# Two chained attention blocks: normalised x through PSUM, a new order at the image boundary, and half-width GpSimd adds

**Trace summary.** The page is one execution under the profiler, slowest core; times in us unless marked ns, Lnnn a source line. Parts: engine busy times, 40 slices in busy tenths (PEclk is TensorE's granted clock), DMA queues, the critical chain, the costliest instruction groups (busy, mean ns, idle before and its releaser), DMA issues.

```text
span 4099.1 us, 58960 instructions
## 1 busy us (share of the span) xinstructions
PE 3936.3 (96%) x21312; PEld 2421.9 (59%) x21312; DVE 2750.6 (67%) x2971; ACT 1678.8 (41%) x2050; POOL 2267.8 (55%) x1034
## 2 busy tenths in 40 slices
PE   7999999999999999999999999999999999999999
PEld 5656556565565556656566565665655656565564
DVE  6766757767677676776767657476675757757464
ACT  3434524445344453444534435243452524525242
POOL 2745636556375572754737546374563736637275
PEclk9999999999999999999999999999999999999999
DMA  2012020120100201102111110101101011020101
GB/s 87 22 37 63 27 63 22 32 68 27 56 28 26 73 27 50 34 21 70 44 60 34 36 63 26 62 21 47 52 26 62 21 54 47 24 75 21 47 14 36
DMA packets 124315, 174.83 MB, mean 43 GB/s; under 512 B 8448, under 2 KB 74112, under 8 KB 123648
## 3 DMA queue, kind: packets, MB, share of 16 engines
q1 hardware_dynamic: 124032, 170.88, 13.1%
HBM read 137.29 MB, written 33.55 MB: 42 GB/s over the span
## 4 chain that ended last, share of the span: by engine, by line
PE 83%; DVE 11%; issue 3%; ACT 1%; DMA 0%; POOL 0%; DVEq 0%; POOLq 0%; SPq 0%; ACTq 0%
PE max_ps L325 18%; PE scores_ps L413 16%; PE scores_ps L399 16%; PE scores_ps L440 11%; PE max_ps L343 7%; PE max_ps L356 5%; PE scores_ps L402 5%; DVE half_max L743 4%; DVE xn L720 3%; DVE scores_ps L755 2%; PE scores_ps L424 2%; PE max_ps L373 1%; PE scores_ps L450 1%; PE scores_ps L343 1%; DVE wqk L668 0%
## 5 line engine op out<-in xcount | busy, mean ns | idle before, releaser
L927 POOL TENSOR_TENSOR e_sum<-e_sum,e 128x1024 f32<-128x1024 f32 x768 | 1880.2, 2448 | 66.4
L594 ACT ACTIVATE e<-scores_ps 128x1024 f32<-128x1024 f32 x1024 | 1050.3, 1026 | 669.7 <-PE scores_ps L402 605.8
L743 DVE TENSOR_REDUCE half_max<-max_ps 128x2 f32<-128x1024 f32 x1024 | 1204.6, 1221 | 78.3 <-PE max_ps L356 65.5
L924 POOL TENSOR_TENSOR e_sum<-e 128x1024 f32<-128x1024 f32 x128 | 311.2, 2431 | 1319.4 <-ACT e L594 1319.4
L413 PE MATMUL scores_ps<-e,v 128*64 128x512 f32 x4096 | 901.5, 592 | 0.0
L325 PE MATMUL max_ps<-xn,wqk 128*128 128x512 f32 x3048 | 751.8, 405 | 59.9 <-DVE xn L720 53.8
L325 PEld LDWEIGHTS max_ps<-xn,wqk 128*128 128x128 f32 x3048 | 584.3, 195 | 186.8 <-issue 59.0
L413 PEld LDWEIGHTS scores_ps<-e,v 128*64 128x64 f32 x4096 | 293.1, 137 | 581.0 <-issue 565.5
L399 PE MATMUL scores_ps<-q_high_t,k_high_t 64*128 64x512 f32 x2048 | 456.6, 432 | 40.2 <-issue 20.6
L356 PE MATMUL max_ps<-k_high_t,q_high_t 64*128 64x512 f32 x2048 | 422.9, 397 | 39.8 <-DVE half_max L743 26.3
L755 DVE RECIPROCAL scores_ps<-scores_ps 128x512 f32<-128x512 f32 x128 | 429.5, 3355 | 21.7 <-PE scores_ps L424 21.7
(11 more groups left out here) (80 smaller groups left out, 3294.0 us busy)
## 6 DMA issues: line engine op xcount, KB each, us to landing
w_raw<-in_wqk SPq DMA_DIRECT2D x128, 256.0 KB, 2.7
x_in<-middle SPq DMA_DIRECT2D x64, 512.0 KB, 4.2
x_in<-in_x SPq DMA_DIRECT2D x56, 512.0 KB, 4.3
x_res<-in_x SPq DMA_DIRECT2D x64, 256.0 KB, 3.0
middle<-y_out SPq DMA_DIRECT2D x64, 256.0 KB, 2.5
x_res<-middle SPq DMA_DIRECT2D x64, 256.0 KB, 3.2
out<-y_out SPq DMA_DIRECT2D x64, 256.0 KB, 2.1
heads_out<-in_x SPq DMA_DIRECT2D x4, 512.0 KB, 5.1
```

Of the source, the lines that this page charges most:

```text
L594: nc.scalar.activation(e[:, jt, :, :], scores_ps[:, score_banks(jt):score_banks(jt) + 2, :], ACT.Exp)\
L743: nc.vector.tensor_reduce(half_max[:, it, :, half], max_ps[:, bank:bank + 2, :], AX_X, ALU.max, negate=True)\
L924: nc.gpsimd.tensor_tensor(total, e[:, 0, :, :], e[:, 1, :, :], ALU.add).then_inc(sum_done.sem, 1)
L927: nc.gpsimd.tensor_tensor(total, total, e[:, jt, :, :], ALU.add).then_inc(sum_done.sem, 1)
```

**Starting point.**

| | before |
|---|---|
| median of 3 runs | 4101.84 us (4101.08 to 4104.84) |
| profiled execution, its own time | 4101.24 us |
| its span | 4099.1 us |
| TensorE busy | 3936.3 us, 96% |
| VectorE busy | 2750.6 us, 67% |
| GpSimd busy | 2267.8 us, 55% |
| ScalarE busy | 1678.8 us, 41% |
| mean granted clock of TensorE | 0.989 |

**Reference program.**

```python
x = group_norm(x, gamma, beta).reshape(B, C, T).transpose(0, 2, 1)
q, k, v = x @ wq.T + bq, x @ wk.T + bk, x @ wv.T + bv        # split into 8 heads of 64
probs = softmax(einsum('bhid,bhjd->bhij', q * scale, k))
ctx = einsum('bhij,bhjd->bhid', probs, v)
out = layer_norm(ctx @ wo.T + bo) + residual                 # layer 0; layer 1 has no layer norm
```

**Change tried.**

- Normalised x no longer goes back to its SBUF tile: ScalarE writes it to two PSUM banks (x_bank), and both splits read it there. It takes banks that the unit has finished with; new waits guard them.
- The two x tiles of unit 6 are split by VectorE ahead of the context's scaling. On ScalarE the x work stands ahead of the weight split.
- The first q tile of the next image waits for each chunk of x by itself, not for all four.
- The weight split that stood in unit 5 moves to the end of unit 4 (W_IN).
- The banks of the projected tiles are taken in another order, and the group statistics use bank 1.
- BOUNDARY gives a new order for the output tiles (o), value tiles (v) and turned tokens (t), for TensorE and VectorE.
- GpSimd adds exponentials one head at a time: two additions of 512 columns for each one of 1024.

```diff
@@ -40,13 +40,19 @@
     (("q", 9), ("k", 5, 0)),
 )
 
-TILE_BANKS = (0, 1, 3)
-TURN_BANK = 2
+TILE_BANKS = (3, 0, 1)
+TURN_BANK, STAT_BANK = 2, 1
 
 VALUE_BANK, SUM_BANK = 0, 1
 STATS_IN = ((0, 1), (2, 3), (), (), (), (), (), ())
 MEANS_IN, VARS_IN, COEF_IN = 2, 3, 4
 X_IN = ((), (), (), (), (), (0, 1), (2, 3), ())
+
+W_IN = (((4,), ()), ((5,), ()), ((6,), ()), ((7,), ()), ((8,), (9,)), ((), ()), ((10,), ()), ((11,), ()))
+
+BOUNDARY = (("o", 0), ("o", 1), ("v", 0), ("o", 2), ("t", 0), ("o", 3), ("t", 1), ("v", 1),
+            ("o", 4), ("t", 2), ("o", 5), ("t", 3), ("v", 2), ("o", 6), ("t", 4), ("o", 7), ("t", 5), ("v", 3),
+            ("t", 6), ("v", 4), ("t", 7), ("v", 5), ("v", 6), ("v", 7))
 
 
 def q_slot(u):
@@ -196,6 +202,10 @@
         def max_banks(m):
             return 2 * ((m + 1) % 2)
 
+        def x_bank(ct):
+
+            return (max_ps[:, 0:2, :] if ct % 2 else scores_ps[:, 2:4, :]).rearrange("p c t -> p (c t)")
+
         def v_bank(jt):
             return (3, 0, 1)[jt % 3]
 
@@ -218,7 +228,7 @@
 
             def load_stats(layer, b, source, img, ct):
                 if ct < 2:
-                    sp.wait_ge(x_low.sem, x_low.at(layer, b, CT))
+                    sp.wait_ge(x_norm.sem, x_norm.at(layer, b, CT))
                 else:
                     sp.wait_ge(bn_done.sem, bn_done.at(layer, b + 1, ct - 1))
                 sp.dma_start(x_in[:, ct % 2, :], source[img, columns_of(ct), :]).then_inc(x_loaded[ct % 2].sem, 16)
@@ -227,7 +237,7 @@
                 if ct < 2:
                     sp.wait_ge(bn_done.sem, bn_done.at(layer, b + 1, ct + 3))
                 else:
-                    sp.wait_ge(x_low.sem, x_low.at(layer, b + 1, ct - 1))
+                    sp.wait_ge(x_norm.sem, x_norm.at(layer, b + 1, ct - 1))
                 sp.dma_start(x_in[:, ct % 2, :], source[img, columns_of(ct), :]).then_inc(x_loaded[ct % 2].sem, 16)
 
             def load_res(layer, b, n):
@@ -256,10 +266,11 @@
                 final = last and layer == LAYERS - 1
                 source, nxt = ((middle, 0) if last else ((x, middle)[layer], b + 1))
                 for u in range(UNITS):
-                    if u + 4 < 2 * PAIRS or not final:
-                        if last and not final and 0 < u <= CT:
-                            sp.wait_ge(wv_low, 1 + u)
-                        load_w(layer, b, u + 4, last)
+                    for i in W_IN[u][0] + W_IN[u][1]:
+                        if i < 2 * PAIRS or not final:
+                            if last and not final and 0 < u <= CT:
+                                sp.wait_ge(wv_low, 1 + u)
+                            load_w(layer, b, i, last)
                     if final:
                         continue
                     if last and u < CT:
@@ -311,16 +322,18 @@
         def _(pe):
             def group_means(layer, b):
                 pe.wait_ge(bn_done.sem, bn_done.at(layer, b, CT))
-                pe.matmul(max_ps[:, 3, 0:CT * PARTS], group_mean, part_means, start=True, stop=True)\
+                pe.matmul(max_ps[:, STAT_BANK, 0:CT * PARTS], group_mean, part_means, start=True, stop=True)\
                     .then_inc(gn_mean_acc.sem, 1)
 
             def group_vars(layer, b):
                 pe.wait_ge(gn_step.sem, gn_step.at(layer, b, 4))
-                pe.matmul(max_ps[:, 3, 0:CT * PARTS], group_mean, g_exp[:, :], start=True, stop=True)\
+                pe.matmul(max_ps[:, STAT_BANK, 0:CT * PARTS], group_mean, g_exp[:, :], start=True, stop=True)\
                     .then_inc(gn_var_acc.sem, 1)
 
-            def project(dst, which, pair, half, chunks, ready):
+            def project(dst, which, pair, half, chunks, ready, parts=None):
                 for kt in chunks:
+                    if parts:
+                        pe.wait_ge(x_low.sem, x_low.at(*parts, kt + 1))
                     for n, (w_part, x_part) in enumerate(((0, 0), (0, 1), (1, 0))):
                         mm = pe.matmul(dst, wqk[:, pair % 2, which, w_part, columns_of(kt)],
                                        xn[:, x_part, kt, columns_of(half, HALF)],
@@ -333,9 +346,9 @@
                     pe.wait_ge(w_low.sem, w_low.at(layer, b, 2 * pair + 1))
                 project(dst, 1, pair, half, chunks, k_acc)
 
-            def q_tile(layer, b, u, dst):
+            def q_tile(layer, b, u, dst, parts=None):
                 pe.wait_ge(w_low.sem, w_low.at(layer, b, 2 * (u // 2) + 2))
-                project(dst, 0, u // 2, u % 2, range(CT), q_acc)
+                project(dst, 0, u // 2, u % 2, range(CT), q_acc, parts)
 
             def v_tile(layer, b, jt, dst):
                 for kt in range(CT):
@@ -357,9 +370,9 @@
                                    k_high_t[OWN[head], u // 2 % 2, columns_of(half, HALF)], start=True, stop=True)
                 mm.then_inc(max_acc.sem, 1)
 
-            def tiles_read(layer, b, later, u, first):
-
-                last_of = {kind: what for kind, *what in TILES[u][first:]}
+            def tiles_read(layer, b, later, u, some):
+
+                last_of = {kind: what for kind, *what in TILES[u][some]}
                 for kind, what in last_of.items():
                     owner = later if what[0] >= (UNITS if kind == "q" else PAIRS) else (layer, b)
                     if kind == "q":
...
@@ -389,6 +402,8 @@
                             pe.wait_ge(ln_done.sem, ln_done.at(1, 0, 0))
                 else:
                     pe.wait_ge(exp_done.sem, exp_done.at(layer, b, KT * u + jt - 1))
+                    if jt == 1 and later:
+                        pe.wait_ge(x_low.sem, x_low.at(*later, X_IN[u - 1][-1] + 1))
                     if jt == 1 and u == 0:
                         if layer == 0:
                             pe.wait_ge(y_done.sem, y_done.at(0, b, 0))
@@ -452,12 +467,10 @@
 
             def next_v(layer, b, jt):
                 if jt == 0:
-                    pass
+                    pe.wait_ge(q_low.sem, q_low.at(layer, b, 2))
                 elif jt == 1:
-                    pe.wait_ge(q_low.sem, q_low.at(layer, b, 2))
-                elif jt == 2:
                     pe.wait_ge(k_low.sem, k_low.at(layer, b, 3))
-                else:
+                elif jt > 2:
                     pe.wait_ge(v_done.sem, v_done.at(layer, b, jt - 2))
                 if jt == 0 and layer:
                     pe.wait_ge(wv_low, 1 + CT)
@@ -470,13 +483,13 @@
                     follows = (layer, b, u + 1) if u + 1 < UNITS else (*later, 0)
                     more = u + 1 < UNITS or not final
                     for jt in range(KT):
-                        score_pair(layer, b, u, jt)
+                        score_pair(layer, b, u, jt, later if u and X_IN[u - 1] and not final else None)
                         if more:
                             if u == 0 and jt < 2:
                                 pe.wait_ge(v_done.sem, v_done.at(layer, b, KT - 1 + jt))
                             elif jt < 2 and (u < UNITS - 1 or not final):
-                                tiles_read(layer, b, later, u - 1, (2, 0)[jt])
-                                if jt == 0 and not final and u - 1 in (MEANS_IN, VARS_IN):
+                                tiles_read(layer, b, later, u - 1, (slice(0, 1), slice(1, None))[jt])
+                                if jt == 1 and not final and u - 1 in (MEANS_IN, VARS_IN):
                                     pe.wait_ge(gn_step.sem, gn_step.at(*later, 1 if u - 1 == MEANS_IN else 5))
                             max_pair(*follows, jt)
                     if u:
@@ -495,23 +508,20 @@
                             continue
                         owner = later if ahead else (layer, b)
                         dst = max_ps[:, TILE_BANKS[i], :]
-                        if ahead:
-                            pe.wait_ge(x_low.sem, x_low.at(*owner, CT))
                         if kind == "q":
-                            q_tile(*owner, what[0] % UNITS, dst)
+                            q_tile(*owner, what[0] % UNITS, dst, owner if ahead and what[0] == UNITS else None)
                         else:
                             pair, half = what
                             k_tile(*owner, pair % PAIRS, half, dst)
                 sums(layer, b, UNITS - 1)
-                for n in range(OUT_TILES + 1):
-                    if n < OUT_TILES:
-                        if n == 0:
-                            pe.wait_ge(wo_loaded, 16 * (layer + 1))
+                pe.wait_ge(wo_loaded, 16 * (layer + 1))
+                for what, n in BOUNDARY:
+                    if what == "o":
                         out_tile(layer, b, n)
-                    if n and not final:
-                        next_v(*later, n - 1)
-                    if n and layer == 0:
-                        token_turn(b, n - 1)
+                    elif what == "v" and not final:
+                        next_v(*later, n)
+                    elif what == "t" and layer == 0:
+                        token_turn(b, n)
 
```

(98 more changed lines are left out.)

**Effect.** Change in run time: -4.0%.

The changed kernel takes 3939.04 us (3937.54 to 3940.8, 4 runs) where the kernel before takes 4101.46 us (4098.11 to 4104.84, 4 runs, the same chip): ratio 0.9604, 95% interval 0.9587 to 0.9621.

What follows compares the result with a forecast made beforehand. TensorE, busy 3936.3 of 4099.1 us, was taken as the bound, so only shorter waits count. Terms 51 + 22 + 20 + 40 = 133 us, less 15 to 20 given back, left about 115: 3985 us, range 3945 to 4045.

Steps and rivals of the forecast that it cites:

- Long subtractions stand behind a GpSimd add: VectorE's low-part subtractions of x, 2842 ns, seem to wait behind a 2448 ns GpSimd add; from PSUM 1.2 to 1.4 us.
- 51 us of x waits: First tile projected for the next image waits 53.8 us for x's low parts; with x in PSUM 51 us go.
- 22 us of waits for row maxima: The same long subtractions make row maxima late, 26.3 us of TensorE waits, of which 22 go.
- 15 to 20 us given back: Cost of extra GpSimd instructions, delaying unit 5 exponentials, and of output tiles following closer on VectorE's token work at the boundary.
- Some 20 us at the layer-0 boundary: TensorE waits 20.8 us for the last turned token; three value tiles behind that turn remove some 20 us.
- Some 40 us given back by the clock: Granted clock is 0.50 after an x wait; its mean of 0.989 is worth 45 us, some 40 come back.

**Why the prediction was right in direction and too small.**

The forecast was 3985 us, within 3945 to 4045; the kernel took 3939.0 us instead of 4101.5. The miss of 46 us has three steps behind it, 48 us in all: some 17 us were given back for GpSimd and the boundary that nothing took, the new order at the boundary was put at 20 us and is worth 32.5, and the banks were put at nothing and are worth 18.2. The place of x in PSUM was also taken for the cause of the x gain, where it is one of two causes that can stand in for each other.

**Main cause.** In the kernel before, TensorE waited in each of 15 images 3.5 us or more for the low parts of the next image's x, and behind each of these waits its granted clock stood at 0.50 for a stretch. VectorE came to those parts late, behind the scaling of the context and a weight split, and took 2842 ns for each in the mean. The change makes them early in two ways, and each one nearly suffices. With x kept in SBUF and full-width GpSimd adds, so that only the order, the waits and the banks were new, the kernel took 3937.6 us, all of the gain, although a subtraction took 2115 ns. With x through PSUM, but the order of units 5 and 6 and the wait for all of x as before, it took 3958.1 us, with a subtraction of 1214 ns. With neither (x in SBUF, late in unit 6, TensorE waiting for all four tiles, a subtraction 2917 ns) it took 4043.5 us. That is 105.9 us more than with x early, of a gain of 162. The gains of the two do not add. Between 4043.5 and the 4099.9 us of the kernel before on that chip lie 56 us, of which the boundary makes 32.5 and the banks 18.2; if these add, some 6 us are left for the weight split that was in unit 5, which no run put back with x late.

**Long subtractions stand behind a GpSimd add, and from PSUM they take 1.2 to 1.4 us: right in size.** They took 1219 and 1220 ns, where it was 2842 ns in the mean and 3367 in the median; a full-width GpSimd add took 2448 ns. The Trainium skill, "SBUF — State Buffer", section "Who interferes with whom", says that a VectorE instruction with two SBUF inputs contends with a GpSimd instruction that reads SBUF, and that one with at most one SBUF input does not (outside the two-port modes). The traces agree: with one input in PSUM no subtraction took over 1.23 us, whether GpSimd added 512 or 1024 columns. But as the account of the gain it was incomplete. I gave PSUM the whole x wait, and the order within the units nothing, though a few rows of the timeline show 4 us of scaling and up to 1.9 us of weight split ahead of x.

**51 us of x waits and 22 us of waits for row maxima: right in sum.** They went from 53.8 to 0.4 and from 26.3 to 6.5 us. But they are not two independent terms. With x late in SBUF, TensorE waiting for all of it and the weight split out of unit 5, the row maxima's waits were 7.0 us and those for x 72.1, together 79.1 where the kernel before had 80.1: it seems that time not lost early in unit 6 is lost at its end.

**15 to 20 us given back: this step failed.** GpSimd did need more time: its additions kept it busy 17.9 us a unit where it was 17.1, close to the 18 that I had put. (An addition of 1024 columns took 2448 ns; the two of 512 took 1303 ns each and overlap a little.) ScalarE's exponentials waited longer for them too, 24.9 us against 9.4, but TensorE did not wait for those exponentials any more than before (0.7 us in both), and its one wait for the sums grew from 3.3 to 4.3 us. With full-width adds the changed kernel took 3937.4 us against 3939.0, less than chips differ by, so the half-width adds bring nothing. Nor did the boundary take anything back. A cost on an engine with idle time was charged to the end.

**A term left out: the banks.** Those of the projected tiles were passed over. Before, the last projected tile of a unit lay in a bank that the first row-max product needs; in the new order it lies in one that the second product needs, which comes a whole score later. The two waits of 6.9 and 6.5 us are gone. Putting the banks back with their waits, and the wait for all of x, which cost nothing there, took 18.2 us.

**Some 20 us at the layer-0 boundary: too small.** The old order put back alone cost 32.5 us. The wait itself was sized well (24.9 us with the old order, 4.9 with the new). Missing was what lies in TensorE's busy time: with the same products it was busy 10.8 us longer in the eight boundaries. That this is transpositions waiting for their token in the weight load (24.3 us against 9.7) is in part argued: where the load waited 0.4 us or more, the step from a value tile to its transposition took 3.3 us instead of 2.8, but no run shows that this is all of it.

**Some 40 us given back by the clock: right.** The mean granted clock went from 0.989 to 1.0, and TensorE's busy time fell by 57.8 us. The runs split that. With x late and TensorE waiting for all of it, the mean granted clock was 0.990 and TensorE was busy 37.0 us longer with the same products than with x early; with the old order at the boundary alone it was busy 16.7 us longer, 10.8 of them in the boundaries themselves.

Sum: 51 + 22 + 20 + 40 = 133 us forecast, 18 for the banks and 12 more at the boundary make 163, and nothing given back: 162 measured. The parts of the sum overlap, so that they meet this closely is partly chance.

**What to carry to other kernels.**

When a bottleneck engine waits for a result, look at what stands in its producer's queue ahead of it before making the producer's instruction faster: here the new order, waits and banks brought all of the gain with the slow instruction kept. Charge extra work to the end only if some wait of the bottleneck engine ends in it, and compare the busy time of the same products besides the waits: 57.8 of the 162 us lay there. A bank order is a wait order: put the tile that is finished last where it is wanted last.

**What the runs showed that I had not expected.**

- A wait of TensorE costs more than its length, and not each time. With x in SBUF and its subtractions late in unit 6, TensorE idled 35.0 us more than with them early and was busy 23.8 us longer with the same products: a microsecond of wait there cost about 1.7. That kernel had 36.2 us of x waits and lost 62.5 us; with TensorE waiting for all of x besides, it had 72.1 us and lost 105.9. Behind the 15 waits of 2.3 us of the former the granted clock fell to 0.50 in eight images and stayed at 1.00 in seven; behind the 15 waits of 4.7 to 5.1 us it fell each time, and with x through PSUM in the old order, 1.1 us of wait in 13 images, it never did. The first image of the former, where the clock stayed after 2.32 us, and then the first of the kernel with the weight split back in unit 5, where 2.45 us of wait had a stretch at 0.50, the lower of the two levels, behind it (columns: stretch, its length, busy times of TensorE, its weight loads, VectorE, ScalarE and GpSimd, granted clock, DMA share, GB/s):

```profile
231.00:234.00 3.00, 3.00 (x13) 2.48 (x14) 0.75 (x1) 0.69 (x1) 0.00 (x0) 1.00 0.02 5
```

```profile
211.00:214.00 3.00, 0.55 (x6) 0.20 (x4) 3.00 (x2) 1.02 (x1) 1.66 (x1) 0.77 0.51 175
214.00:217.00 3.00, 3.00 (x16) 2.31 (x18) 1.53 (x2) 1.02 (x1) 0.00 (x0) 0.50 0.73 216
```

- The adds of GpSimd and the subtractions of VectorE slow each other. GpSimd's half-width add took 1344 ns in the mean with the subtraction in SBUF and 1303 ns with it in PSUM, its full-width add 2489 and 2419 ns; a subtraction in SBUF took 1767 ns beside half-width adds and 2115 ns beside full-width ones. VectorE's weight split, which has both inputs in SBUF, took 1418 ns with half-width adds and 1099 ns with full-width ones, x in PSUM in both: the shorter adds did not let it in sooner. Why was not tested.
